# Two equal feed-forward parts of 256 rows and a new placement of the jobs on the ticks of a Mamba kernel

**Profiler page.** One profiled execution on the slowest core, in us unless ns is written; L12 is line 12 of the kernel. 1 busy time (PEld: TensorE's weight loads), 2 busy tenths in 40 slices (PEclk: granted clock), 3 DMA queues, 4 the chain that ended last, 5 costly groups with the idle time before them and its releaser, 6 DMA issues.

```text
span 4767.1 us, 60207 instructions
## 1 busy us (share of the span) xinstructions
PE 3723.7 (78%) x14592; PEld 2106.0 (44%) x14592; DVE 4329.8 (91%) x4525; ACT 2941.4 (62%) x6242; POOL 3801.6 (80%) x2316
## 2 busy tenths in 40 slices
PE   2446978878797887978788697887879788797878
PEld 0113534445353544535445353544535354453555
DVE  2999999999999999999999999999999999999951
ACT  4566666666666667666666766666666666766521
POOL 4888888798887888888888888878888888888731
PEclk6677989989898998989999898998989899898989
DMA  4544545554444544445454454555445455444522
GB/s 131 165 130 134 157 137 157 155 159 131 143 148 137 166 148 138 142 146 152 142 169 141 127 158 138 147 158 162 130 128 156 135 158 152 148 137 143 156 77 75
DMA packets 332317, 680.80 MB, mean 143 GB/s; under 512 B 86848, under 2 KB 88128, under 8 KB 331904
## 3 DMA queue, kind: packets, MB, share of 16 engines
q1 hardware_dynamic: 331904, 676.19, 48.0%
HBM read 583.58 MB, written 92.27 MB: 142 GB/s over the span
## 4 chain that ended last, share of the span: by engine, by line
PE 34%; DVE 26%; POOL 17%; issue 12%; SPq 5%; ACT 4%; DMA 2%; DVEq 1%; POOLq 0%; ACTq 0%
PE misc L463 31%; DVE dA L927 13%; POOL states L812 10%; DVE states L937 7%; POOL tmp L824 3%; PE y L463 3%; SPq L395 2%; DMA gate_up_w<-gu_scratch 1%; SPq L376 1%; ACT dA L619 1%; POOL xc L831 1%; DVE misc L973 1%; DVE misc L966 1%; DVE hid L959 1%; ACT tmp L642 1%
## 5 line engine op out<-in xcount | busy, mean ns | idle before, releaser
L812 POOL TENSOR_TENSOR states<-dd_rep,b_rep 128x1024 f32<-128x1024 f32 x1024 | 2404.8, 2361 | 488.0 <-PE y L463 486.4
L927 DVE TENSOR_TENSOR_SCAN dA<-dA,carry,states 128x512 f32<-128x512 f32 x2048 | 2592.3, 1277 | 90.9 <-ACT dA L619 81.3
L619 ACT ACTIVATE dA<-dd_rep,a_neg 128x512 f32<-128x512 f32 x2048 | 1331.4, 684 | 974.2 <-DVE states L937 918.4
L463 PE MATMUL misc<-xnT,gate_up_w 128*128 128x256 f32 x6144 | 1487.7, 400 | 208.7 <-DVE dd L976 132.8
L463 PEld LDWEIGHTS misc<-xnT,gate_up_w 128*128 128x128 f32 x6144 | 1208.3, 200 | 589.1 <-issue 246.5
L937 DVE TENSOR_TENSOR states<-dA,c_rep 128x1024 f32<-128x1024 f32 x1024 | 1233.2, 1204 | 0.0
L463 PE MATMUL y<-states,fold 128*32 128x512 f32 x4096 | 569.3, 679 | 548.6 <-DVE states L937 548.6
L463 PE MATMUL misc<-down_w,hid 128*128 128x512 f32 x1536 | 681.2, 595 | 20.7 <-DVE hid L959 20.7
L463 PE MATMUL misc<-x_in,in_w 128*128 128x512 f32 x1024 | 530.7, 646 | 98.6 <-ACT xnT L714 56.8
L463 PEld LDWEIGHTS y<-states,fold 128*32 128x32 f32 x4096 | 115.8, 118 | 884.9 <-issue 615.1
L463 PEld LDWEIGHTS misc<-down_w,hid 128*128 128x128 f32 x1536 | 288.0, 190 | 390.7 <-issue 385.1
(11 more groups left out here) (63 smaller groups left out, 2954.9 us busy)
## 6 DMA issues: line engine op xcount, KB each, us to landing
dd_rep<-dd_scratch SPq DMA_DIRECT2D x4096, 64.0 KB, 2.1
gate_up_w<-gu_scratch SPq DMA_DIRECT2D x384, 512.0 KB, 4.1
dd_scratch<-dd SPq DMA_DIRECT2D x128, 512.0 KB, 5.2
b_rep<-bc_scratch SPq DMA_DIRECT2D x256, 128.0 KB, 2.8
c_rep<-bc_scratch SPq DMA_DIRECT2D x256, 128.0 KB, 3.2
x_in<-xT_dram SPq DMA_DIRECT2D x32, 512.0 KB, 5.2
res<-x_dram SPq DMA_DIRECT2D x16, 1024.0 KB, 5.4
out_dram<-xn SPq DMA_DIRECT2D x16, 1024.0 KB, 4.4
```

Source lines behind the costliest of these rows:

```text
L463: return nc.tensor.matmul(out_, lhsT, rhs, start=(k == 0), stop=(k == n - 1), skip_group_check=True)
L619: nc.scalar.activation(dA[:, k % 2, j, :], dd_rep[:, r, 0, :], ACT.Exp, scale=a_neg[:, hh, BLK * b + r, 2 * p + j:2 * p + j + 1]).then_inc ...
L812: nc.gpsimd.tensor_tensor(states[:, k % SLOTS, :, :], dd_rep[:, r, 1, :].unsqueeze(1).broadcast_to([P, 2, T]), b_rep[:, 2 * p:2 * p + 2, : ...
L927: last = nc.vector.tensor_tensor_scan(dA[:, k % 2, j, :], dA[:, k % 2, j, :], states[:, k % SLOTS, j, :], carry[:, hh, BLK * b + r, n1:n1 ...
```

**Old kernel.**

| | before |
|---|---|
| median of 3 runs | 4770.08 us (4769.02 to 4770.92) |
| the profiled execution's own time | 4769.01 us |
| its span in the profile | 4767.1 us |
| VectorE busy | 4329.8 us (91%) |
| GpSimd busy | 3801.6 us (80%) |
| TensorE busy (matmul) | 3723.7 us (78%) |
| ScalarE busy | 2941.4 us (62%) |
| DMA | 142 GB/s over the span |

**Computes.**

```python
xz = einsum('bld,ed->ble', x, in_w)          # 256 -> 2 x 512 channels
xh, z = split(xz, 2)
xc = silu(causal_conv4(xh) + conv_b)
dt, B, C = split(einsum(xc, xproj_w))        # 32, 16, 16
delta = softplus(einsum(dt, dt_w) + dt_b)
h_t = h_{t-1} * exp(delta * A) + delta * B * xc    # 16 states per channel, over 8192 rows
y = (sum_s(h * C) + xc * D) * silu(z)
hidden = einsum('bld,od->blo', y, out_w)
# both blocks side by side, then:
x = layernorm(x + hidden)                     # norm 1
x = layernorm(x + (silu(x @ Wg) * (x @ Wu)) @ Wd)   # 512 -> 1536 -> 512, norm 2
```

**Change tried.** The feed-forward's second block of 256 rows gets its down projections (W2, W3) and its norm 2 in the even half after the next (part "tail"), so that each half holds two W jobs. Norm 2 is done for two row blocks at a time, and stored so; norm 1 is applied to row blocks 0 and 1 at tick 11 and to 2 and 3 at tick 27. All ticks of Z, D, T, G and W are new. The load of the next x_in is issued at tick 25 in place of 31. The number of banks (3) is the same. The semaphores of the norms are split in one set for each norm.

```diff
-D_TICK = (19, 21, 24, 26)
-Z_TICK = (10, 14, 22, 30)
+D_TICK = (19, 22, 24, 27)
+Z_TICK = (3, 14, 18, 24)
 O_TICK = (6, 7)
-NORM1_STATS, NORM1_RSTD, NORM1_APPLY = 8, 9, 11
-NORM2_STATS, NORM2_RSTD, NORM2_APPLY = 1, 2, 4
-TURN_TICK = (13, 9)
-G_TICK = [(0, k) for k in (15, 16, 17, 19, 21, 24, 26, 27, 28, 29, 30, 31)] + \
-         [(1, k) for k in (11, 12, 13, 14, 15, 16, 17, 19, 21, 24, 26, 27)]
-W_TICK = [[(1, 0), (1, 1), (1, 2)], [(1, 3), (1, 4), (1, 5)], [(1, 28), (1, 29), (1, 29)], [(1, 30), (1, 31), (1, 31)]]
-DOWN_TICK = [(1, 3), (1, 6), (1, 30)]
+NORM1_STATS, NORM1_RSTD, NORM1_APPLY = 8, 9, (11, 27)
+NORM2_STATS, NORM2_RSTD, NORM2_APPLY = 15, 16, 18
+TURN_TICK = 13
+G_TICK = [(0, k) for k in (14, 16, 17, 21, 22, 23, 25, 26, 27, 29, 31)] + [(1, k) for k in (0,)] + \
+         [(1, k) for k in (14, 16, 17, 20, 21, 22, 23, 25, 26, 27, 28, 29)]
+W_TICK = [[(h, k) for k in ks] for h in (1, 0) for ks in ((2, 3, 6), (9, 11, 12))]
+DOWN_TICK = [(1, 8), (1, 13), (0, 8), (0, 13)]
...
 def parts_of(c, h, chunks):
     if c < 0:
         return {"front"} if h == 1 else set()
-    if c >= chunks:
-        return {0: {"fin", "ffn"}, 1: {"ffn"}}[h]
+    if c > chunks:
+        return {"tail"} if h == 0 else set()
+    if c == chunks:
+        return {0: {"fin", "ffn", "tail"}, 1: {"ffn"}}[h]
     parts = {"scan"}
+    if c > 1 and h == 0:
+        parts.add("tail")
...
             step(CH)
+            step(CH + 1)
...
+        def norm2_of(c, hh):
+            return (2 * (c - 1), (0, 1)) if hh else (2 * (c - 2) + 1, (2, 3))
...
-                    if "scan" in parts and k == 31 and not (isinstance(c, int) and c == CH - 1):
+                    if "scan" in parts and k == Z_TICK[3] + 1 and not (isinstance(c, int) and c == CH - 1):
                         filled(sp, MiscJob(c, hh, "Z3", CH))
                         sp.dma_start(x_in[:, hh, :, :],
...
                 def turn_norm(j2):
                     j = job(f"T{2 * hh + j2}")
-                    pe.wait_ge(s_norm, (2 * (c - 1) + 1) * TB)
+                    pe.wait_ge(s_norm[0], (c - 1) * TB + 2 * (hh + 1))
...
+                    for tb in range(4):
+                        for third in range(3):
+                            if W_TICK[tb][third] == (hh, k) and ("ffn" if tb < 2 else "tail") in parts:
+                                down(tb, third)
                     if "ffn" in parts:
-                        if TURN_TICK[hh] == k:
+                        if TURN_TICK == k:
                             turn_norm(0)
                             turn_norm(1)
-                        for tb in range(4):
-                            for third in range(3):
-                                if W_TICK[tb][third] == (hh, k):
-                                    down(tb, third)
...
-                    if hh == 0 and not early(c, 2) and k == NORM2_STATS:
-                        j = down_out(c - 1, 1, 3)
-                        freed(dve, j)
-                        norm_stats(1, c - 2)
+                    for tb in range(4):
+                        if DOWN_TICK[tb] == (hh, k) and ("ffn" if tb < 2 else "tail") in parts:
+                            last_down = down_out(c, hh, tb)
+                    if "tail" in parts and k == NORM2_STATS or "ffn" in parts and hh == 1 and k == NORM2_STATS:
+                        freed(dve, last_down)
+                        norm_stats(1, *norm2_of(c, hh))
```

More of the change, by code:

```diff
@@ L84, in pe_order @@
                 out.append((k, f"D{b}", "front", None))
-        if TURN_TICK[hh] == k:
-            out += [(k, f"T{2 * hh}", "ffn", None), (k, f"T{2 * hh + 1}", "ffn", None)]
         for tb in range(4):
@@ L89, in pe_order @@
                 if W_TICK[tb][third] == (hh, k):
-                    out.append((k, f"W{tb}", "ffn", third))
+                    out.append((k, f"W{tb}", "ffn" if tb < 2 else "tail", third))
+        if TURN_TICK == k:
+            out += [(k, f"T{2 * hh}", "ffn", None), (k, f"T{2 * hh + 1}", "ffn", None)]
         for f, at in enumerate(G_TICK):
@@ L277, in mamba_pair_ffn_kernel @@
         s_gated = sem("y_gated")
[L278 to L281, removed]
+        s_stats = [sem(f"norm{w}_stats") for w in (1, 2)]
+        s_mv = [sem(f"norm{w}_mean_var") for w in (1, 2)]
+        s_rstd = [sem(f"norm{w}_rstd_steps") for w in (1, 2)]
+        s_norm = [sem(f"norm{w}_applied") for w in (1, 2)]
         s_gth = sem("gate_tanh_ready")
@@ L412, in half @@
                         load_rows(un, qn, *((0, 0), (1, 0), (0, 1))[k - 28], early(c, 0))
[L413 to L418, removed]
+                    if "ffn" in parts and hh == 1 and k == NORM2_APPLY + 3 or "tail" in parts and k == NORM2_APPLY + 3:
+                        n, bs = norm2_of(c, hh)
+                        sp.wait_ge(s_norm[1], 2 * n + 2)
+                        sp.dma_start(out[bass.ds(n * 2 * P, 2 * P), :].rearrange("(b p) f -> p b f", p=P),
+                                     xn[:, bs[0]:bs[0] + 2, :]).then_inc(s_stored, 16)
+                    if hh == 0 and k == NORM1_APPLY[1] + 2 and "scan" in parts and not early(c, 1):
+                        sp.wait_ge(s_norm[0], c * TB)
                         sp.dma_start(res[:, :, :], x[bass.ds(c * T, T), :].rearrange("(b p) f -> p b f", p=P)
@@ L452, in _ @@
             over_chunks(sp, step)
-            sp.wait_ge(s_norm, 2 * CH * TB)
-            sp.dma_start(out[(CH - 1) * T:, :].rearrange("(b p) f -> p b f", p=P), xn[:, :, :]).then_inc(s_stored, 16)
-            sp.wait_ge(s_stored, 16 * CH)
+            sp.wait_ge(s_stored, 16 * 2 * CH)
         @block.tensor
@@ L547, in down @@
                         if tb % 2 == 0:
-                            pe.wait_ge(s_hid, 24 * (c - 1) + FT * (tb // 2) + f + 1)
+                            pe.wait_ge(s_hid, 24 * (c - 1 - tb // 2) + FT * (tb // 2) + f + 1)
                         last = mm(misc[:, j.bank, :], hid[:, f, (tb % 2) * P:(tb % 2 + 1) * P],
@@ L698, in z_tanh, with norm_apply @@
                     nc.scalar.activation(zs[:, b % 2, :], misc[:, j.bank, :], ACT.Tanh).then_inc(s_zth, 1)
[L700 to L705, removed]
+                def norm_apply(which, n, bs):
+                    act.wait_ge(s_rstd[which], 4 * (n + 1))
+                    if which == 0 and not early(n, 1):
+                        act.wait_ge(s_stored, 16 * (2 * n - 1 + bs[0] // 2))
                     for b in bs:
@@ L708, in norm_apply @@
                                              bias=shift[:, which, b:b + 1], scale=rstd[:, which, b:b + 1]
-                                             ).then_inc(s_norm, 1)
+                                             ).then_inc(s_norm[which], 1)
                 def turned_norm_out(j2):
@@ L752, in half @@
                                 z_tanh(b)
-                    if hh == 0 and not early(c, 2) and k in (NORM2_APPLY, NORM2_APPLY + 1):
-                        norm_apply(1, c - 2, (0, 1) if k == NORM2_APPLY else (2, 3))
+                    if "tail" in parts and k == NORM2_APPLY or "ffn" in parts and hh == 1 and k == NORM2_APPLY:
+                        norm_apply(1, *norm2_of(c, hh))
                     if "ffn" in parts:
-                        if hh == 0 and k in (NORM1_APPLY, NORM1_APPLY + 1):
-                            norm_apply(0, c - 1, (0, 1) if k == NORM1_APPLY else (2, 3))
-                        if TURN_TICK[hh] + 1 == k:
+                        if hh == 0 and k in NORM1_APPLY:
+                            norm_apply(0, c - 1, (0, 1) if k == NORM1_APPLY[0] else (2, 3))
+                        if TURN_TICK + 1 == k:
                             turned_norm_out(0)
@@ L769, in _ @@
             over_chunks(act, step)
[L770 to L773, removed]
         @block.gpsimd
@@ L785, in _, with rstd_steps @@
             pool.wait_ge(s_zero, 6 + NF)
[L787 to L797, removed]
+            def rstd_steps(w, n, bs):
+                back = (1, 2)[w]
+                pool.wait_ge(s_mv[w], n + 1)
+                if not early(n, back):
+                    pool.wait_ge(s_norm[w], (n + 1 - back) * len(bs))
+                at = slice(bs[0], bs[-1] + 1)
+                nc.gpsimd.tensor_tensor(var_eps[:, w, at], mv[:, w, at, 1], eps_c[:, at], ALU.add).then_inc(s_rstd[w], 1)
+                nc.gpsimd.tensor_tensor(negm[:, w, at], mv[:, w, at, 0], minus_one[:, at], ALU.mult).then_inc(s_rstd[w], 1)
+                pool.wait_ge(s_rstd[w], 4 * n + 2)
+                nc.gpsimd.tensor_tensor(rstd[:, w, at], var_eps[:, w, at], minus_half[:, at], ALU.pow).then_inc(s_rstd[w], 1)
+                pool.wait_ge(s_rstd[w], 4 * n + 3)
+                nc.gpsimd.tensor_tensor(shift[:, w, at], negm[:, w, at], rstd[:, w, at], ALU.mult).then_inc(s_rstd[w], 1)
             def half(c, hh):
@@ L851, in half @@
                         dbu_of(un, k + LEAD - UNITS, early(c, 0))
-                    if hh == 0 and not early(c, 2) and k == NORM2_RSTD:
-                        rstd_steps(1, c - 2)
```

(26 more changed lines are left out.)

**Predicted.** The prediction took VectorE to bound the middle, so only its idle time could be won. From 4770 us it took 67 (wait at xn) and 15 (drain), giving 4688, then gave back about 17 for collisions: 4705 us, range 4660 to 4765.

**Outcome.** Run time went down by 3.5%.

The kernel after takes 4601.59 us (median of 4 runs, 4594.98 to 4606.08), against 4769.55 us for the kernel before, run beside it. The ratio is 0.9648, with a 95% interval of 0.9636 to 0.9660, so it is 3.5% faster. The forecast was 4705 us, with a range of 4660 to 4765 us. The direction was right; the time lies outside the range.

The account below looks back on a forecast made before the run.

Parts of the forecast that it names:

- Most of the 67 us at the addition to xn go: VectorE's wait at the addition to xn for two late odd-half down projections, about 67 us, was expected mostly to go.
- TensorE's uneven load: In the middle, TensorE was read as busy 112.0 us in the even half and 131.3 us in the odd one.
- The waits for the exponentials stay or shift a little: VectorE's waits for ScalarE's exponentials, 51.0 us in 2750 us, were expected to stay or shift a little.
- The 17 us given back for collisions: About 17 us lost to new collisions, as in the odd half's ticks 20 to 29, crowded with TensorE jobs.
- The drain: 15 us forecast: At the kernel's end, the last output projection waits for less down-projection and norm 2 work ahead of it, saving 15 us.
- The way to the other side: Dense odd-half ticks make y sums late, GpSimd delivers late, VectorE's scans stop: about 4800 us; slower by over 0.2%: 0.13.

**Why the forecast had the direction right and the size wrong.**

The rows are worked on in chunks of two halves, an even and an odd one, and each half in 32 ticks. The jobs placed on the ticks are the gate (Z), delta (D), the transposes (T), the gate-up products (G) and the down projections (W0 to W3); W2 and W3 went to the next even half. x_in is the input tile, loaded anew for each chunk.

**The main cause.** The kernel is bound by VectorE, and its listed waits fell from 12.4 to 2.7 us per chunk (124.2 and 26.8 us in ten chunks); 1.6 us more per chunk is busy time that went with the stops. That is the 11.3 us by which a chunk got shorter, and the chunks are 162 of the 170 us of the whole. What removed the stops is the new placement as one whole, in which TensorE waits neither for x_in nor long for a bank, and ScalarE has its exponentials ready. No single part does it, and the parts don't add up: put back one group at a time they cost 3.6 to 19.8 us per chunk, where the whole gained 11.3. The new placement without the early load of x_in took 4743 us (ratio 0.994 to the kernel before), without the new Z and D ticks and the early load 4889 us (1.026), and with W0 and W1 crowded again 4644 us (0.974), where the whole took 4602 us (0.965). On the kernel before, W2 and W3 moved alone (with a load made later with them) gave 4793 us (1.006), the Z and D ticks with the early load 4904 us (1.027), and both together 4856 us (1.018).

**The line that is worth most by itself was not in the forecast at all.** It priced the down projections, the collisions and the drain, and gave the six ticks by which x_in is loaded sooner no term. Put back alone, that one line costs 9.7 us per chunk and 140 of the 168 us gained. It can stand so early only because the last Z job, which reads x_in, moved from tick 30 to 24. In the kernel before TensorE waits for x_in only 0.5 us per chunk, which looks like nothing to win. But there the down jobs filled the time in which the transfer was under way; once they are moved, the late load is bare. With W2 and W3 moved and the load still late, TensorE's wait for x_in was 4.2 us per chunk, all in the even half, just ahead of which these jobs had stood before. With the down jobs cut to a third and their ticks kept it was 11 us, in both halves. The early load doesn't pay by itself either: with it and the new Z and D ticks on the kernel before, that wait is gone, and the kernel is 2.7% slower.

**"Most of the 67 us at the addition to xn go": right in amount, and wrong in the reason.** That wait was 114.0 us in the run with 45.6 us of it in the drain, and in the ten middle chunks it went from 48.3 us to none. The forecast laid it to the two down projections in the last four ticks of the odd half, W2 and W3. But 42 of the 48.3 us stood where W0 and W1 are read, at ticks 3 and 6. With W2 and W3 moved and the rest of the jobs left, 43.0 us of it stayed, and the kernel was 0.6% slower. With only W0 and W1 put back in a crowd, 19.1 us of it came back and a chunk took 3.6 us more. So it went because W0, W1 and the jobs around them were spread too, and that this number came in is luck.

**TensorE's uneven load was only part of it.** With two thirds of each down job left out and all ticks kept, the kernel took 4691 us against 4766 us, of which 34 us were the shorter drain; a chunk took 279.2 us, and 34.6 of the 48.3 us at xn were still there. Order and waits count beside the sum of the work in a half. How much, this run leaves open, since TensorE's granted clock fell with its work (0.92 to 0.87).

**"The waits for the exponentials stay or shift a little": this is the step that failed in the sum.** They were 55.9 us in ten chunks and are 9.0 us, which makes an estimated 70 us over some 15 chunks, for which the sum had nothing. By the same estimate the wait at xn gave 72 us, the gate step of the feed-forward (hid), 17.4 us to 0.6 us, another 25 us, and the busy time that went with the stops 24 us, while new stops took some 26 us; 162 us were measured. ScalarE goes through its ticks in order, so its wait for a job of TensorE or GpSimd holds the exponentials behind it. With the load of x_in late, it stood 3.49 us at the copy of xh, and the scan stopped 1.11 us for the exponentials; with W0 and W1 crowded again, 1.4 us per chunk of this wait came back at tick 8. The Trainium skill says the same of the queue, on the page "PSUM — Partial Sum Buffer", section "Engine vs sequencer instructions": the queues of ScalarE and VectorE are strictly first in, first out. The traces agree. A wait of VectorE for ScalarE should have been followed back to what held ScalarE, and in these two cases it leads to what the change moves. Of all stops of VectorE, 3.4 us per chunk stood at ticks 9 to 20 of the odd half, where seven gate-up jobs stood on seven ticks in a row, from two ticks behind the transposes. They are 0.1 to 0.5 us in all four kernels with the new T and G ticks and 2.0 to 4.3 us in the five with the old ones. That it was the row of seven is not shown, as T and G were never moved alone.

**The cost of a stop was undercounted.** In ten chunks the listed waits fell from 191 to 36 in number, and VectorE's busy time by 16.2 us, 0.1 us for each stop that went; the forecast had no term for it.

**The 17 us given back for collisions did not appear.** The dense ticks 20 to 29 of the odd half have gaps of well under 1 us each. Collisions of this kind are real, though: with the new Z and D ticks among the old G ticks, TensorE waited 15.6 us per chunk for a bank that a D job held, against 9.3 us in the kernel before and 3.2 us in the kernel after. The forecast counted TensorE's time in those ticks and not which bank each job gets.

**The drain: 15 us forecast, 15.8 us measured, for other reasons.** The expected shorter way to the transposes did not come: they begin 34.0 us after the start of the last scan, before 34.7 us. The gain lies behind them: 6.7 us up to the second transposes (71.7 to 65.0 us), 3.5 us from there to the last addition to xn, and 4.9 us at the very end (13.5 to 8.6 us), where norm 2 is done for two row blocks and not for four. Between the transposes about half of the gain goes with TensorE's granted clock. Before, TensorE had 0.2 us of work in the 8 us of norm 1, and its clock was at the lower level (0.50 of full speed, 1.2 GHz) in the 8 us behind; over the 72 us it was busy 66.9 us at a mean of 0.94. After, W2 and W3 fill that gap, the clock stays at the upper level, and TensorE is busy 63.4 of 65 us. How much the moved down jobs give in all is open: with the Z and D ticks and the load of x_in changed alone, the drain already took 179.8 us in place of 189.0 us.

**The way to the other side did not happen.** GpSimd's wait for the y sums fell from 299.3 to 162.3 us in the stretch 1450 to 4200 us.

**The start costs 7 us**, which the forecast left out: the first scan is 4.2 us later, and the first two halves are 3.0 us longer.

What stays open is the share of Z and D by themselves. With the load late, the old Z and D ticks cost 10.1 us per chunk more (290.8 against 280.7); no kernel had the old D ticks with an early load, and the old Z ticks rule it out.

**What to carry to other kernels.**

Where engines run through a fixed table of jobs, list for each transfer when it is issued, when it lands and when it is first needed, also where the trace shows no wait for it: a job ahead of its user can hide a late load, and moving that job lays it bare. Follow each short wait of the bounding engine back through the in-order engine that released it before calling it fixed, and ask at which job each wait of a summed row stands: here 87% of the row belonged to other jobs than the forecast took it for. And don't judge such a placement by its parts: here both groups of parts that were tried on the old kernel, each by itself and the two together, made it slower (by 0.6, 2.7 and 1.8%), and the whole made it 3.5% faster.

**What the runs showed of the hardware.**

The load of x_in, 512 KB, took a median of 5.2 us from issue to landing in the kernel before, 4.3 us in the kernel after, and up to 11.3 us in the kernel with W2 and W3 moved alone. The loads of the gate-up weights, of the same size, took 3.3 to 11.9 us in the kernel after, with a median of 4.5 us. The Trainium skill gives a fit for one transfer by itself, about 2 us and the bytes at 436 GB/s, on the page "SBUF — State Buffer", section "The DMA setup-cost knee"; by it this would be an estimated 3.2 us. The shortest of all these loads took 3.3 us, so the trace agrees for that one, and the medians here are 1 to 2 us above the fit.

The queue that issues transfers is itself a thing to plan: in the kernel with the late load a group of eight loads of 64 KB kept it 3.6 to 4.7 us, and the load meant for the last tick left 4.5 us after the half was over.

VectorE's instructions overlap by 0.08 us in the records where nothing stops them (a scan of 1.28 us is followed after 1.20 us). The Trainium skill's page "Perfetto Trace Analysis", section "Per-instruction lifecycle: what the profiler-reported window actually captures", says that the reported end includes the acknowledged write, after the next instruction may have begun to read. The traces agree, and a stop costs that overlap on top of its own length.

TensorE's granted clock fell to the lower level behind a gap in its work in the drain (0.50 in the 8 us that follow 8 us with 0.2 us of work), and stayed at the upper level where down projections filled the same gap. It also fell in the middle, from 0.92 to 0.87, when two thirds of each down projection were left out.
